# Lookup operands written straight into zeroed places by 32 small transfers a quad, in place of GpSimd products

### Which function is being tuned?

```python
def dequant_kbit(qweight, lut, bit):
    ...
    for p in range(bit):
        bits = (qweight[p][:, :, None] >> shifts & 1).reshape(O, I32 * 32)
        idx = idx | bits << p
    return jnp.take_along_axis(lut, idx, axis=1)      # one table a row of weights
...
w_l = dequant_kbit(qweight, lut4, 4)                  # 16 entries a row
w_h = dequant_kbit(qweight, lut8, 8)                  # 256 entries a row
y = jnp.where(norm(x) > 64, x @ w_h.T, x @ w_l.T) + bias
x = x + y      # x in the product is first convolved with a long kernel, one per h
...
x = x + second_layer(x)    # LoRA, then a mixture of experts
```

### What was edited?

Pool's products and the tables' staging buffer go. `lb` becomes one place for each of the four pairs, zeroed once by Pool; SP writes only the non-zero blocks, from the tables' copy in DRAM, with 8 transfers a pair (one for each o: 16 partitions, 2 pieces of 102 bytes on each), 32 a quad in two halves of 16. The order of a row's three parts and columns in `lb` changes, so the matmul reads its columns in 8 runs of 17. Pool keeps the masked product of x and the scatter of rows, the latter now behind the next-but-one quad's masked product. A small buffer of another stage moves.

```diff
-        lb = [u[:, 512 * i:512 * i + 408].bitcast(BF16).rearrange("p (g s o a) -> p g s o a", g=2, s=3, o=8)
-              for i in range(2)]
+        lb = u[:, 0:NPAIR * 408].bitcast(BF16).rearrange("p (r g o s a) -> p r g o s a", r=NPAIR, g=2, o=8, s=3)
...
+            lb_src = lut_parts.rearrange("(q r g o) (b w) -> q r o b g w", q=NQ, r=NPAIR, g=2, w=LW)
...
+                def tables_in(half):
+
+                    if first:
+                        sp.wait_ge(parts_stored, 16)
+                        sp.wait_ge(lb_zero, 1)
+                    else:
+                        sp.wait_ge(unit_done, q * 12 + 6 * half)
+                    for r in range(2 * half, 2 * half + 2):
+                        for o in range(8):
+                            sp.dma_start(lb[16 * o:16 * o + 16, r, :, o].rearrange("b g s a -> b g (s a)"),
+                                         lb_src[bass.ds(q, 1), r, o].rearrange("q b g w -> (q b) g w")[:, :, 0:3 * A17]
+                                         ).then_inc(lb_in[half], 16)
+
                 codes_in(0)
                 if not first:
                     toeplitz_in(1, toe_hi_in, conv_hi)
                 codes_in(1)
-                sp.wait_ge(parts_stored, 16)
-                sp.wait_ge(lb_done, q * 4 + 4)
-                sp.sem_inc(held, 1)
-                sp.dma_start(lp, lp_src[bass.ds(q, 1)]).then_inc(lp_in, 16)
+                tables_in(0)
                 if first:
+                    tables_in(1)
                     sp.wait_ge(k_stored, 80)
                     toeplitz_in(1, toe_hi_in, conv_hi)
                 toeplitz_in(0, toe_lo_in, conv_done)
+                if not first:
+                    tables_in(1)
...
-                pl.wait_ge(lp_in, q * 16 + 16)
-                for pr in range(NPAIR):
-                    if pr == 3 and not first:
-                        scatter(q - 1)
-                    pl.wait_ge(unit_done, q * 12 + 3 * pr + 3)
-                    for g in range(2):
-                        ins = pl.tensor_tensor(
-                            lb[pr % 2][:, g],
...
-                    ins.then_inc(lb_done, 1)
...
+            masked(1)
+            with pl.Fori(2, NQ) as q:
+                masked(q)
+                scatter(q - 2)
+            scatter(NQ - 2)
             scatter(NQ - 1)
...
                 if j == 0:
                     pe.wait_ge(oh_done, q * 4 + pr + 5)
-                    pe.wait_ge(lb_done, q * 4 + pr + 5)
+                    if pr % 2 == 0:
+                        pe.wait_ge(lb_in[pr // 2], q * 256 + 256)
...
-                                           lb[pr % 2][:, g, part].rearrange("p o a -> p (o a)"), start=(part == 0),
+                                           lb[:, pr, g, :, part], start=(part == 0),
```

More of the change, by code:

```diff
@@ L166, in build_kernel @@
         mask_rev = w2b[:, 7168:7680].bitcast(BF16)
-        lp = w2b[:, 7680:7680 + 8 * LW // 2].bitcast(BF16).rearrange("p (g w) -> p g w", w=LW)
-        lb = [u[:, 512 * i:512 * i + 408].bitcast(BF16).rearrange("p (g s o a) -> p g s o a", g=2, s=3, o=8)
-              for i in range(2)]
-        junk = u[:, 1024:1536].bitcast(BF16)
+        lb = u[:, 0:NPAIR * 408].bitcast(BF16).rearrange("p (r g o s a) -> p r g o s a", r=NPAIR, g=2, o=8, s=3)
+        junk = ruv[:, 6 * L:6 * L + 512].bitcast(BF16)
         toe = r3[:, :].rearrange("p (h c) -> p h c", h=4)
@@ L257, in build_kernel @@
         xq_in = sem("xq_in"); toe_hi_in = sem("toe_hi_in"); toe_lo_in = sem("toe_lo_in")
-        conv_hi = sem("conv_hi"); rep_in = [sem("rep_in0"), sem("rep_in1")]; lp_in = sem("lp_in")
-        xm_done = sem("xm_done"); lb_done = sem("lb_done"); oh_done = sem("oh_done")
+        conv_hi = sem("conv_hi"); rep_in = [sem("rep_in0"), sem("rep_in1")]; lb_in = [sem("lb_in0"), sem("lb_in1")]
+        xm_done = sem("xm_done"); lb_zero = sem("lb_zero"); oh_done = sem("oh_done")
         px_full = sem("px_full"); px_free = sem("px_free"); conv_done = sem("conv_done"); ys_done = sem("ys_done")
@@ L314, in _ @@
             sp.dma_start(lut4_in, a["L0_ffn_lut4"].rearrange("(o p) b -> p o b", p=P)).then_inc(lut_loaded, 16)
-            sp.dma_start(u[0:E, 0:L], a["L1_ffn_W"][0:E, :]).then_inc(aw_in, 16)
+            sp.dma_start(ruv[0:E, 6 * L:7 * L], a["L1_ffn_W"][0:E, :]).then_inc(aw_in, 16)
             sp.dma_start(aw[:, :, 0:R1_], a["L1_ffn_A"].rearrange("(k p) r -> p k r", p=P)).then_inc(aw_in, 16)
@@ L329, in _ @@
             lo_rep = bass.AP(code_lo.tensor, 0, [[64 * L, NQ], [8 * L, 8], [L, 8], [0, 16], [1, L]])
-            lp_src = lut_parts.rearrange("(q g o) (b w) -> q (o b) g w", q=NQ, g=8, w=LW)
+            lb_src = lut_parts.rearrange("(q r g o) (b w) -> q r o b g w", q=NQ, r=NPAIR, g=2, w=LW)
             toe_src = bass.AP(k_pad.tensor, 1, [[4 * KPAD, NQ], [1, P], [KPAD, 4], [1, L]])
@@ L496, in _ @@
             pl.sem_inc(xm_done, 1)
-            pl.sem_inc(lb_done, 4)
+            pl.memset(u[:, 0:NPAIR * 408], 0.0).then_inc(lb_zero, 1)
             pl.memset(zeros, 0.0).then_inc(pool, 1)
@@ L546, in scatter, with masked @@
                                       ).then_inc(scattered, 16)
-            def quad(q, first):
+            def masked(q):
                 pl.wait_ge(xq_in, q * 64 + 64)
@@ L554, in quad @@
                                  mask_rev.rearrange("p (c l) -> p c l", c=KC), ALU.mult).then_inc(xm_done, 1)
-                pl.wait_ge(lp_in, q * 16 + 16)
-                for pr in range(NPAIR):
-                    if pr == 3 and not first:
-                        scatter(q - 1)
-                    pl.wait_ge(unit_done, q * 12 + 3 * pr + 3)
-                    for g in range(2):
-                        ins = pl.tensor_tensor(
-                            lb[pr % 2][:, g],
-                            lp[:, 2 * pr + g, 0:3 * A17].rearrange("p (s a) -> p s a", s=3).unsqueeze(2)
-                            .broadcast_to([P, 3, 8, A17]),
-                            cc(C_OWN, 8).unsqueeze(1).unsqueeze(3).broadcast_to([P, 3, 8, A17]), ALU.mult)
-                    ins.then_inc(lb_done, 1)
-            quad(0, True)
+            masked(0)
             pl.wait_ge(pe_k, 1)
@@ L574, in _ @@
             pl.tensor_copy(fill[:, L:L + 2].bitcast(I32), sc[:, S_FILL:S_FILL + 2]).then_inc(fill_made, 1)
-            with pl.Fori(1, NQ) as q:
-                quad(q, False)
+            masked(1)
[3 more added lines that the diff above has]
+            scatter(NQ - 2)
             scatter(NQ - 1)
@@ L845, in _ @@
             for k in range(KC):
-                pe.transpose(ps[:, 3, E * k:E * k + E], u[0:E, P * k:P * k + P], ident[0:E, 0:E])
+                pe.transpose(ps[:, 3, E * k:E * k + E], ruv[0:E, 6 * L + P * k:6 * L + P * k + P], ident[0:E, 0:E])
             pe.transpose(ps[0:R1_, 3, 64:72], lim_sb[0:E, 0:R1_], ident[0:E, 0:E]).then_inc(aw_full, 1)
```

### What does the profiler show before the change?

The page is one execution under the profiler, slowest core; times in us unless marked ns, Lnnn a source line. Parts: engine busy times, 40 slices in busy tenths (PEclk is TensorE's granted clock), DMA queues, the critical chain, the costliest instruction groups (busy, mean ns, idle before and its releaser), DMA issues.

```text
span 1236.2 us, 22516 instructions
## 1 busy us (share of the span) xinstructions
PE 1049.1 (85%) x7798; PEld 742.7 (60%) x7798; DVE 564.6 (46%) x1259; ACT 254.9 (21%) x684; POOL 305.4 (25%) x261
## 2 busy tenths in 40 slices
PE   0004898888988988959999999889999789999998
PEld 0003566665666665634444444489999668677776
DVE  5984788888888888820000122342210012311211
ACT  3294122222221222210010000132121430101000
POOL 6732434433343433422222333210000000000000
PEclk9997999999999999979999999989999898999999
DMA  5123555655555555365454443282401540332221
GB/s 121 55 89 98 139 161 175 177 168 156 167 173 171 170 156 161 102 185 159 146 148 126 113 114 93 73 173 42 47 20 66 186 158 1 100 115 92 98 94 51
DMA packets 181046, 149.53 MB, mean 121 GB/s; under 512 B 117021, under 2 KB 145181, under 8 KB 180872
## 3 DMA queue, kind: packets, MB, share of 16 engines
q1 hardware_dynamic: 167672, 121.57, 35.3%
q0 software_dynamic: 7472, 26.88, 6.4%
q10 hardware_dynamic: 5856, 0.44, 0.3%
HBM read 117.27 MB, written 33.68 MB: 122 GB/s over the span
## 4 chain that ended last, share of the span: by engine, by line
PE 77%; DVE 9%; ACT 5%; issue 5%; DMA 2%; ACTq 1%; DVEq 0%; SPq 0%; POOL 0%; POOLq 0%
PE ps L1002 26%; PE ps L972 19%; PE ps L878 13%; PE ps L894 10%; DVE ps L1274 2%; PE ps L1039 2%; PE ps L1095 2%; PE ps L958 1%; ACT w L662 1%; ACT w L669 1%; DVE act L1290 1%; DVE w L1164 1%; DVE w L1166 1%; PE ps L1027 1%; PE ps L887 1%
## 5 line engine op out<-in xcount | busy, mean ns | idle before, releaser
L878 PE MATMUL ps<-ruv,act 128*128 128x136 bf16 x3072 | 217.1, 229 | 43.0 <-ACT w L685 42.7
L878 PEld LDWEIGHTS ps<-ruv,act 128*128 128x128 bf16 x3072 | 194.2, 101 | 94.0 <-ACT w L685 57.4
L1274 DVE COPY_PREDICATED ps<-w,ps 128x384 f32<-128x384 uint8 (+7 forms) x768 | 210.0, 325 | 71.7 <-PE ps L878 63.6
L972 PE MATMUL ps<-w,act 128*128 x544 | 238.3, 596 | 0.9 <-ACT act L727 0.8
L1002 PE MATMUL ps<-mt,xs 128*128 128x512 f32 x768 | 184.3, 399 | 0.0
L972 PEld LDWEIGHTS ps<-w,act 128*128 128x128 f32 x544 | 102.6, 191 | 123.9 <-issue 123.9
L1002 PEld LDWEIGHTS ps<-mt,xs 128*128 128x128 f32 x768 | 144.7, 189 | 36.5 <-issue 7.4
L561 POOL TENSOR_TENSOR ruv<-w,cst 128x408 bf16<-128x408 bf16 x128 | 117.7, 941 | 152.5 <-PE ps L878 112.7
L894 PE MATMUL ps<-ruv,w 128*32 128x512 f32 (+3 forms) x1536 | 142.1, 496 | 11.8 <-DMA ruv<-k_pad 11.8
L1002 PE MATMUL ps<-w2t,xs 128*128 128x356 f32 (+1 forms) x864 | 141.5, 326 | 3.3 <-DVE w2t L1371 3.3
L1002 PEld LDWEIGHTS ps<-w2t,xs 128*128 128x128 f32 x864 | 141.3, 189 | 3.5 <-issue 3.5
(11 more groups left out here) (200 smaller groups left out, 832.3 us busy)
## 6 DMA issues: line engine op xcount, KB each, us to landing
ruv<-k_pad SPq DMA_DIRECT2D x128, 256.0 KB, 3.7
act<-code_lo SPq DMA_DIRECT2D x128, 128.0 KB
act<-x_rows SPq DMA_DIRECT2D x32, 512.0 KB, 4.2
ruv<-sorted_rows SPq DMA_DIRECT2D x17, 520.0 KB, 3.6
w<-in_x SPq DMA_DIRECT2D x64, 128.0 KB, 4.2
out_rows<-act SPq DMA_DIRECT2D x16, 512.0 KB, 2.9
w<-in_L_ffn_W SPq DMA_DIRECT2D x8, 512.0 KB, 4.8
w<-in_L_cond_W SPq DMA_DIRECT2D x8, 512.0 KB, 4.8
```

What stands on the lines that cost most here:

```text
L878: mm = pe.matmul(ps[:, 2 + 2 * j + g, at:at + A17 * 8], oh[pr % 2][:, g, k * P:k * P + P], lb[pr % 2][:, g, part].rearrange("p o a -> p (o ...
L972: mm = pe.matmul(ps[:, bank, :], y_t[j % 2][:, k], w01[:, bass.ds(kind * (KC * L) + (L * k + TC * half), TC)], start=(k == 0), stop=(k == ...
L1274: ve.copy_predicated(rows[:, :, :, 0:w], m.unsqueeze(3).broadcast_to([P, 2, 8 * (end - first), w]), rows[:, :, :, w:2 * w]).then_inc(mux[s ...
```

### What were the times without the change?

| what | value |
|---|---|
| median of 3 runs | 1238.8 us (1236.7 to 1240.56) |
| the profiled execution | 1238.22 us, its span 1236.2 us |
| first and last lookup matmul (L878) start | 108.0 and 529.6 us |
| one quad in the middle (SP's first codes transfer to the next quad's) | 302.59 to 328.20 us, so 25.6 us |
| busy in 300.00 to 325.60 us: PE, DVE, ACT, Pool | 22.02, 21.37, 5.81, 9.99 us; granted PE clock 0.99 of full, DMA share 0.56 |
| idle of PE before L878, over the whole span | 43.0 us, of it 42.7 us behind ACT L685 (the take of a unit) |
| Pool's products (L561) | 128, 941 ns each, 117.7 us |
| SP idle in the first quad | its last issue before the Toeplitz transfers starts at 85.48 us, the Toeplitz ones at 112.28 us |

### Did it help?

Slower: a run takes 5.9% more time than it did.

| | before | after |
|---|---|---|
| median | 1237.75 us (4 runs) | 1311.26 us (1310.22 to 1313.76, 4 runs) |
| ratio | | 1.0589, 95% interval 1.0569 to 1.0609 |
| profiled execution, its span | 1238.22, 1236.2 us | 1310.22, 1308.1 us |
| last lookup matmul starts | 529.6 us | 599.9 us |
| one quad in the middle | 25.6 us | 29.83 us |

The change makes the kernel slower by 73.5 us. The stage of the 16 quads ends 70.3 us later, so nearly all of the loss lies in it.

What follows compares the result with a forecast made beforehand. SP's issue queue was taken to bound the lookup quads: 26.7 us against 25.6 us, costing 1.1 to 1.7 us in each of 15 quads, 17 to 26 us, hiding DVE's gain; forecast 1260 us, range 1222 to 1296 us.

Steps and rivals of the forecast that it cites:

- The old products were never what PE waited for, and SP would become the limit.: Lookup quads: PE waits 2.7 us a quad for DVE and ACT, not Pool's products; SP would need 26.7 of 25.6 us.
- One small issue costs about 0.45 us, so SP comes to 26.7 us a quad.: SP's queue: 12.7 us of issues a quad, plus 14.4 us for 32 new ones, less 0.4 us for the removed one.
- A loss of 1.1 us a quad: Lookup quads: SP's loop of 26.7 us exceeds the 25.6 us quad; 1.1 to 1.7 us lost in each of 15.
- The low Toeplitz transfers come late for the convolution after unit 1.: SP's single issue order: these transfers queue behind 16 table issues, so each quad takes SP's loop, 26.7 us or slightly more.
- The issues of the first quad are free.: First lookup quad: SP has 27 us idle, so its 32 new issues add no time.
- DVE's gain of about 1.5 us a quad disappears behind SP.: Four compares a quad, 2.32 us beside Pool's products, 1.28 us alone; at most 22 us over 15 quads, hidden by SP.
- No change in PE's matmul from reading runs of 17 columns.: PE's lookup matmuls: the new operand order was expected to cost nothing, though no profile row showed it.

### Why was the prediction wrong in size and right in direction?

The main cause of the slowdown: SP issues every transfer of the lookup stage one after the other, and 32 more small ones a quad fill its queue. It then needs 29.83 us in a quad of the middle and 30.16 us on average, with no wait anywhere from 150 to 600 us, where a quad took 25.65 us. Over 15 quads that 4.5 us is 68 us of the 73.5 us (1237.75 to 1311.26 us); the early quads were longer still (in the second the groups of 16 table issues took 8.61 and 8.78 us, in the middle about 7.97 us). It was shown in both directions: the changed kernel with its transfers merged in twos (16 issues, same bytes and pieces) took 1227.5 us, and the kernel before with 32 idle issues added took 1333.19 us.

Point by point:

- *The old products were never what PE waited for, and SP would become the limit.* Right, as these two runs show.
- *One small issue costs about 0.45 us, so SP comes to 26.7 us a quad.* This is the step that failed: the term for SP's queue was too small. A new issue comes every 0.50 us (32 of them: 15.9 us, not 14.4), and the sum left out the gaps between the groups of issues, which take 2.24 us a quad. The other issues came out a little cheaper, 11.7 us in place of 12.3. Together 29.83 us in place of 26.7. Both terms could have been read beforehand. A group of four issues was divided by four, but it ends with the last issue itself: in the kernel before, the four for x take 1.89 us, and with about 0.33 us for the last that is 0.52 us from one start to the next. As for the gaps, there four Toeplitz issues end at 322.08 us and those of x, whose wait was met when Pool's product of x ended at 320.34 us, begin at 322.72 us. A loss of 1.1 us a quad was a small difference of two large numbers, and 3.1 us missing from one of them multiplied it by four; the range should have allowed for that.
- *The low Toeplitz transfers come late for the convolution after unit 1.* Right: it waited for them 13 times, 15.4 us in all. A second path was missed: DVE waited 43.8 us for the scatter of rows, which landed in 7.3 us where it took 5.0 us before. With the table transfers merged in twos this wait vanished and the landing took 4.8 us, so it is a consequence of the 32 transfers and not of Pool's new order; with 32 idle issues added to the kernel before, Pool's order as it was, DVE waited for the scatter too, 13.1 us.
- *The issues of the first quad are free.* Right: its 32 take 14.84 us inside SP's idle time, and the first Toeplitz issues begin at 111.46 us, before at 112.28 us.
- *DVE's gain of about 1.5 us a quad disappears behind SP.* Right that it disappears, but the rows were misread. The compare of 2.32 us in the kernel before ran from 319.12 us beside Pool's masked product of x, which stays; a compare beside table products took 1.75 us. Rows of that kernel, of Pool and DVE:

```profile
318.20 2.14 POOL L552 TENSOR_TENSOR w<-w 128x1024 f32<-128x1024 f32 x1
325.17 1.73 POOL L561 TENSOR_TENSOR ruv<-w,cst 128x408 bf16<-128x408 bf16 x2 [0.89 <-PE ps L878]
```

```profile
326.23 1.75 DVE L1308 TENSOR_SCALAR act<-act,cst 128x2048 bf16<-128x2048 uint8 x1
```

  In the changed kernel the compares fell by only 6.3 us in all (107.6 to 101.3 us), as the one beside the product of x grew in most quads, to about 3 us. With the table transfers merged in twos none meets the product of x: the compares then take 1280 ns on average in place of 1735 ns, 28 us less in all, PE's wait for ACT falls from 42.7 us to 12.9 us, its wait for Toeplitz transfers grows from 11.8 us to 26.4 us, and that kernel is 10 us faster than the one before. These two rows, of Pool and of DVE, are from the changed kernel:

```profile
314.78 2.14 POOL L563 TENSOR_TENSOR w<-w 128x1024 f32<-128x1024 f32 x1 [24.78 <-DMA w<-in_x]
```

```profile
314.89 3.11 DVE L1311 TENSOR_SCALAR act<-act,cst 128x2048 bf16<-128x2048 uint8 x1
```

  The compare starts 0.11 us after Pool's product of x and ends 1.1 us after it; alone it takes 1.28 us. So the two did not share, and one stood for most of the other's length. The Trainium skill (SBUF — State Buffer, "SBUF: two separate sides") says that the pair of ports which DVE and GpSimd share is locked for a whole instruction; this trace agrees.
- *No change in PE's matmul from reading runs of 17 columns.* Wrong, by little: with that order alone in the kernel before, the matmuls were busy 3% longer (223.7 against 217.1 us) and the kernel took 1243.82 us, 6 us more. At full clock 18 of them took 1.33 us in place of 1.24 us.

### What carries over to other kernels?

A queue that issues transfers is an engine with a busy time of its own. Add up its issues and the gaps between their groups for one round before adding more, count here 0.50 us from one small issue to the next (0.77 us for those of the codes, 128 KB each), and look at how much idle time is left. If the sum comes near the round, merge transfers first: here half as many with the same bytes turned a loss of 5.9% into a gain of 0.9%. The Trainium skill (DMA: Bandwidth & Descriptors, "Rules for kernel authors") advises merging many small transfers into a large one, and these runs agree, with 3.2 KB a transfer.

### What did the runs show of the hardware that was not expected?

- The price of an issue on SP did not follow its pieces here: transfers of 32 pieces of 102 bytes were issued every 0.50 us, and so were those of 64 pieces. The issue instruction was 0.32 us of that. It is not the same for all transfers: those of the codes took 0.60 us, and the next began about 0.77 us after the start.
- A matmul whose 136 columns come in 8 runs of 17 was 5 ns slower than one with contiguous columns (18 in 1.33 us against 1.24 us).
